# Scan kernel: GpSimd in place of ScalarE keeps the state columns, and two VectorE steps move between the scans

### What does this kernel compute?

```python
x = layernorm(x + mamba(x))
x = layernorm(x + channel_mix(x))

def mamba(x):
    u, z = split(x @ in_w.T)
    u = silu(causal_conv(u))
    dt, B = split(u @ x_proj_w.T)              # 1 and 16 columns
    delta = softplus(dt * dt_w + dt_b)         # 2048 channels
    # A = -exp(A_param), 2048 x 16
    h = exp(A * delta) * h + delta * B         # A = -exp(A_param); step by step in time
    y = sum_n(h * B)
    return ((y + u * D) * silu(z)) @ out_w.T + out_b
```

### What was edited?

The copy of the last columns leaves ScalarE and goes to GpSimd, ahead of its product of the odd pair; the scans wait for GpSimd's semaphore in place of ScalarE's. On VectorE the product with delta goes from behind the second scan pair to behind the third, and the gate from inside the third pair to inside the fourth. On TensorE the sums of pairs 6 and 7, the `u * D` matmul and the exponents of the third to sixth pair that the slot serves go some way back among the projections. In slot 12 of a chunk the silus come behind the last exp.

```diff
@@ tensor_program, each slot
+            next_e(0)
+            upto(0.03)
             if 1 <= g <= TILES:
                 state_sum(g - 1, 6)
-            next_e(0)
             upto(0.05)
+            next_e(1)
+            upto(0.12)
             if 1 <= g <= TILES:
                 state_sum(g - 1, 7)
-            upto(0.1)
-            next_e(1)
-            upto(0.17)
+            upto(0.18)
+            next_e(2)
+            upto(0.26)
             if 1 <= g <= TILES:
                 skip(g - 1)
-            upto(0.18)
-            next_e(2)
             upto(0.28)
             next_e(3)
-            upto(0.3)
+            upto(0.34)
             given += held
             if live(c):
                 state_sum(g, 0)
-            upto(0.32)
+            upto(0.36)
             if live(c):
                 state_sum(g, 1)
-            upto(0.4)
+            upto(0.42)
+            next_e(4)
+            upto(0.44)
             if live(c):
                 state_sum(g, 2)
-            next_e(4)
@@ scalar_program, decay(P)
             act.activation(flat(dec_of(P)), p_e[:], AF.Exp).then_inc(a_exp, 1)
-            if P % 2 == 0 and 4 <= P and P - 4 < LAST * KE * NP:
-                keep_state(P - 4)
-
-        def keep_state(P):
-            w.wait_ge(v_scan, 2 * P + 4)
-            i, j = P % 4, P // NP % KE * N + P % NP * 2
-            act.activation(s_state[:, j:j + 4], s_hall[:, i:i + 2, :, TC - 1].rearrange("p a b -> p (a b)"),
-                           AF.Copy).then_inc(a_state, 1)
@@ scalar_program, each slot
-            if 6 <= m <= 12:
+            if 6 <= m <= 11:
                 silus()
             exp(7)
...
-            if 1 <= m <= 5:
+            if 1 <= m <= 5 or m == 12:
                 silus()
@@ vector_program, scans(g, p, both)
                 w.wait_ge(g_hb, P - 3)
-                w.wait_ge(a_state, min(P // 2 - 1, LAST * KE * NP // 2))
+                w.wait_ge(g_state, min(P // 2 - 1, LAST * KE * NP // 2))
@@ vector_program, each slot, behind scans(g, 1)
-            if 1 <= g <= TILES:
-                times_delta(g - 1)
             if on:
                 scans(g, 2, (0,))
             if early:
                 mixes(c, m, 0, 1)
+            if on:
+                scans(g, 2, (1,))
+            if 1 <= g <= TILES:
+                times_delta(g - 1)
+            if on:
+                scans(g, 3, (0,))
             if 1 <= g <= TILES:
                 gate(g - 1)
             if on:
-                scans(g, 2, (1,))
+                scans(g, 3, (1,))
             if not early:
                 mixes(c, m, 0, 0)
...
-            if on:
-                scans(g, 3)
             if not early:
                 mixes(c, m, 0, 1)
@@ gpsimd_program
+        def keep_state(P):
+            i, j = P % 4, P // NP % KE * N + P % NP * 2
+            pool.tensor_copy(out=s_state[:, j:j + 4].rearrange("p (a b) -> p a b", a=2),
+                             in_=s_hall[:, i:i + 2, :, TC - 1]).then_inc(g_state, 1)
+
         def times_h(g, p):
             P = g * NP + p
             w.wait_ge(*readout("xb", g // KE))
             w.wait_ge(v_scan, 2 * P + 2)
+            if P % 2 and g < LAST * KE:
+                keep_state(P - 1)
             if P >= 3:
                 w.wait_ge(pe_sum, P - 2)
```

More of the change, by code:

```diff
@@ L256, in build_program @@
     a_ltail = sem("a_ltail")
-    a_state = sem("a_state")
     a_brep = sem("a_brep")
@@ L286, in build_program @@
     g_split = sem("g_split")
+    g_state = sem("g_state")
     g_hb = sem("g_hb")
```

### Where does the old version spend its time?

The page is one execution under the profiler, slowest core; times in us unless marked ns, Lnnn a source line. Parts: engine busy times, 40 slices in busy tenths (PEclk is TensorE's granted clock), DMA queues, the critical chain, the costliest instruction groups (busy, mean ns, idle before and its releaser), DMA issues.

```text
span 3248.2 us, 51371 instructions; the slowest of 8 cores (3220.5 to 3248.2 us)
## 1 busy us (share of the span) xinstructions
PE 2589.4 (80%) x12640; PEld 1269.3 (39%) x12640; DVE 2868.4 (88%) x2956; ACT 2423.7 (75%) x3828; POOL 2695.0 (83%) x1220
## 2 busy tenths in 40 slices
PE   6457767878887888878888888888888888867786
PEld 2112223433443344433443334433444334432365
DVE  5567888899989999899999999999999999988874
ACT  3546765688877887688877888788877888766745
POOL 1678998889888998899989898989889898988850
PEclk9667877999999999999999999999999999977898
DMA  7778766755485555755566555755466555663450
GB/s 152 183 168 166 185 143 181 201 156 167 142 214 177 176 149 162 201 176 161 157 197 185 169 160 161 218 168 173 142 214 176 172 157 163 199 181 114 127 184 27
DMA packets 417841, 544.39 MB, mean 168 GB/s; under 512 B 45937, under 2 KB 334606, under 8 KB 412626
## 3 DMA queue, kind: packets, MB, share of 16 engines
q1 hardware_dynamic: 404690, 513.76, 53.3%
q0 software_dynamic: 12864, 27.34, 6.1%
HBM read 406.31 MB, written 176.69 MB: 179 GB/s over the span
## 4 chain that ended last, share of the span: by engine, by line
DVE 23%; PE 23%; issue 19%; POOL 14%; ACT 11%; DMA 7%; SPq 2%; DVEq 1%; ACTq 0%; POOLq 0%
DVE s_hall L1327 20%; PE p_d L651 14%; POOL s_hb L1526 10%; PE p_Y L651 5%; ACT s_dec L971 4%; POOL s_sp L1517 4%; PE p_e L651 3%; DMA dl_rows<-s_sp 2%; ACT L971 2%; DMA s_wb<-wout_bf 1%; DVE s_mix L1398 1%; DMA s_wx<-wx_bf 1%; SPq L432 1%; DVE s_stat L1375 1%; ACT L1052 1%
## 5 line engine op out<-in xcount | busy, mean ns | idle before, releaser
L1526 POOL TENSOR_TENSOR s_hb<-s_hall,s_brep 128x1024 fp32r<-128x1024 f32 x1024 | 2396.8, 2365 | 318.2 <-DVE s_hall L1327 255.6
L1327 DVE TENSOR_TENSOR_SCAN s_hall<-s_dec,s_state,p_B 128x512 f32<-128x512 f32 x2048 | 2454.8, 1258 | 125.1 <-ACT s_dec L971 62.0
L971 ACT ACTIVATE s_dec<-p_e 128x1024 f32<-128x1024 f32 x1024 | 1045.7, 1021 | 522.3 <-PE p_e L651 496.8
L651 PE MATMUL p_Y<-s_hb,s_sel 128*128 128x512 f32 x2048 | 823.1, 491 | 220.5 <-POOL s_hb L1526 217.5
L651 PE MATMUL p_e<-s_x,s_wx 64*128 64x512 bf16 x2048 | 425.4, 407 | 280.3 <-ACT s_dec L971 210.5
L651 PEld LDWEIGHTS p_Y<-s_hb,s_sel 128*128 128x128 f32 x2048 | 368.4, 209 | 428.4 <-issue 398.0
L651 PEld LDWEIGHTS p_e<-s_x,s_wx 64*128 64x128 bf16 x2048 | 113.6, 93 | 684.2 <-issue 684.2
L1517 POOL TENSOR_TENSOR s_sp<-s_f,s_sp 128x1026 bf16<-128x1026 f32 x128 | 272.4, 2128 | 97.5 <-ACT s_sp L1009 93.2
L651 PE MATMUL p_d<-s_xbf,s_wz 128*128 128x512 bf16 x1024 | 302.2, 397 | 0.7 <-DVE s_mix L1398 0.2
L651 PE MATMUL p_d<-s_xbf,s_win 128*128 128x512 bf16 x896 | 267.7, 403 | 4.3 <-ACT s_u L1045 2.8
L971 ACT ACT_TABLE_LOAD x128 | 164.2, 1283 | 48.0 <-PE p_e L651 43.1
(11 more groups left out here) (126 smaller groups left out, 2753.2 us busy)
## 6 DMA issues: line engine op xcount, KB each, us to landing
s_x<-dl_rows SPq DMA_DIRECT2D x512, 256.0 KB, 4.7
dl_rows<-s_sp SPq DMA_DIRECT2D x128, 512.0 KB, 3.0
dl_rows<-s_sp SPq DMA_DIRECT2D x256, 256.0 KB, 3.5
s_wz<-win_bf SPq DMA_DIRECT2D x128, 256.0 KB, 6.0
s_wx<-wx_bf SPq DMA_DIRECT2D x128, 256.0 KB, 4.9
s_win<-win_bf SPq DMA_DIRECT2D x112, 256.0 KB, 4.3
s_wb<-wout_bf SPq DMA_DIRECT2D x15, 1024.0 KB, 7.8
s_wkb<-wv_bf SPq DMA_DIRECT2D x30, 512.0 KB, 6.1
```

The source lines that it names most:

```text
L651: return pe.matmul(out, lhsT, rhs, start=first, stop=last, skip_group_check=True)
L971: act.activation(flat(dec_of(P)), p_e[:], AF.Exp).then_inc(a_exp, 1)
L1327: dve.tensor_tensor_scan(out=h_of(g, p)[:, j, :], data0=dec_of(P)[:, j, :], data1=p_B[:], initial=s_state[:, i:i + 1], op0=OP.mult, op1=OP ...
L1526: pool.tensor_tensor(out=s_hb[P % 3][:], in0=h_of(g, p)[:], in1=s_brep[g // KE % 2][:].unsqueeze(1).to_broadcast([128, 2, TC]), op=OP.mult ...
```

### How fast was the old version?

| | before |
|---|---|
| median of 3 timed runs | 3242.99 us (3239.28 to 3340.49) |
| profiled execution, its own time | 3249.79 us |
| its span, slowest core | 3248.2 us (all cores 3220.5 to 3248.2) |
| VectorE (DVE) busy | 2868.4 us, 88% |
| GpSimd (POOL) busy | 2695.0 us, 83% |
| TensorE (PE) busy | 2589.4 us, 80% |
| ScalarE (ACT) busy | 2423.7 us, 75% |
| chain that ended last, by engine | DVE 23%, PE 23%, issue 19%, POOL 14%, ACT 11%, DMA 7% |

### Did it help?

Run time went up by 2.0%.

The changed kernel took 3300.05, 3305.57 and 3310.59 us; executions in which one die ran at a lower clock are left out here and below (of this kernel one, 3460.85 us). The kernel before took 3239.28 and 3242.99 us beside it. The ratio to the kernel before is 1.0198, with a 95% interval of 1.0157 to 1.0239: the change costs 2%, some 64 us. The profiled execution has 3300.05 us and a span of 3298.5 us on its slowest core.

A forecast was written before the change was run, and what follows sets the result against it. The prediction took VectorE as the bound, with GpSimd nearly so once VectorE waits less. From 3243 us it took 130 us of VectorE waits and added 67 us of GpSimd copies: 3180 us, range 3125 to 3240 us.

The forecast's parts named there:

- VectorE's waits go away, I keep 130 us: VectorE ahead of product with delta, gate and in scans: most of 178.8 us of waits goes, 130 us counted as gain.
- the two bounds: Where the change acts, VectorE and GpSimd run almost without pause, filling 88% and 83% of the span with their smaller work.
- 448 copies at 150 ns, 67 us, all of it counted: On GpSimd: 448 last-column copies, estimated 150 ns each, add 67 us, all counted because GpSimd is then nearly the bound.
- The strongest way to the slower side: On GpSimd: a copy costs 500 ns, not 150, so 224 us and 3337 us; slower by over 2% had chance 0.06.

### Why was the prediction wrong?

**The main cause of the 2%** is a step that the prediction never mentioned. (A slot is the program's share for one tile of 128 channels; a chunk of 512 steps has 16, numbered 0 to 15.) The text on the change names two VectorE steps that move, the product with delta and the gate. The diff moves a third: the first channel-mix step of a slot goes from behind the third scan pair to behind the fourth, 2.4 us later. In the slots 8 to 11 TensorE's first key projection writes the result buffer (bank) that this step frees, and in slot 8 it also reads what the step makes. TensorE takes its matmuls in order, so it stood 2.1 to 2.5 us in each of these four slots, and waited for mix steps 58.0 us in all against 4.9 before. With this step alone put back the changed kernel took 1.0017 of the time before (0.9971 to 1.0062) in place of 1.0198; with this step alone moved, the kernel before took 1.0141. In six chunks the four slots took 537.5 us before, 592.7 changed, 538.7 with the step back, 588.3 with the step alone late.

**"VectorE's waits go away, I keep 130 us"**: the step that failed in the sum. It took 130 us off for three waits of VectorE: for the last sums of the tile ahead of the product with delta, ahead of the gate, and for the kept last columns in the scans. Of their 178.8 us, 92.2 us stayed (39.9 + 42.8 + 9.5), so 86.6 went; and a wait that the sum left out, that of the scans for ScalarE's exps, grew by 145.1 us, from 62.0 to 207.1. All of VectorE's pauses ahead of scans, product and gate were 255.5 us before (125.1 + 90.6 + 39.8) and 309.0 after (225.9 + 40.2 + 42.9). Part of it remains with the mix step back: 88.2 us gone, 120.6 us come on the profiled core and about 100 on the others. The prediction took VectorE and GpSimd as the two bounds and each wait as removable by itself. But sums, exponents and projections stand in one stream on TensorE, and a pause in it delays them all. When the product with delta is later, everything that TensorE has behind the `u * D` matmul can be later too: with the change made but TensorE's order left as it was, TensorE waited 205.9 us for the product, VectorE waited 327.3 us for exps, and the kernel took 1.0519 of the time before. The changed order of TensorE repairs 3.2% of this; it is not the cause of the loss but the condition on which the later product is bearable.

By the Trainium skill, "PSUM — Partial Sum Buffer", Engine vs sequencer instructions, matmuls start and complete in program order. The timeline agrees: sums whose product was ready stood behind a key projection that waited 2.09 us.

**"448 copies at 150 ns, 67 us, all of it counted"**: a copy took 189 ns and all took 84.5 us, so the term was some 20% low, but the time does not follow it. The copies moved to GpSimd and nothing else changed made the kernel take 1.0033 of the time before (1.0006 to 1.0060), about 11 us more; with the changed orders and the mix step back, taking them off GpSimd again brought nothing (1.0049 against 1.0017). The strongest way to the slower side, named as a copy of 500 ns, was the wrong one.

**What the prediction had right** shows only in part of the kernel. In the slots 12 to 15 and 0 the changed kernel takes 691.6 us in six chunks against 717.8, and its first chunk 361.6 us against 380.4. Slot 12, where the silus were also moved and the mix step is not late, fell from 24.2 to 21.9 us; some 0.7 of that is a mix step that now stands ahead of the product with delta and counts to slot 11. I did not separate the silus from the rest there.

**Open**: why the slots 1 to 7 stay some 42 us longer in six chunks even with the mix step back. The trace has TensorE waiting 345.9 us for ScalarE ahead of exponents (210.5 before), and ScalarE waiting 100.8 us for the input projection (39.7 before). That fits exponents which come earlier in TensorE's order than ScalarE can take them, so that the projection behind them, and then ScalarE, are late. But the new order cannot be all of it. The five kernels with the later product and gate took 1016.0 to 1041.8 us in these slots, the longest two of them with TensorE's old order; the three with both in their old place took 974.8 to 979.3. And with the copies back on ScalarE these slots still took 1016.0 us, so the copies are not it. What the five have in common is the later product and gate (slot 12's silus lie outside), which cost there in either order of TensorE. By which waits is argued and not shown: the later product by itself, and TensorE's new order by itself, were not tried.

### What carries over to other kernels?

List every instruction that the diff moves, not only those that its title names, and ask for each who reads it and what stands behind that reader. In an engine that takes its work in order, a wait is paid by all that follows: here 2.1 to 2.5 us ahead of one projection delayed sums, products and exps, and each of the four slots became 1.4 to 3.2 us longer. And a wait that is removed counts only where nothing else would have ended a little later: before the change, the slots 8 to 11 had VectorE busy for 97% of their time, so they had little to give and everything to lose.

### What was not expected of the hardware?

A pause of 2.1 us in a TensorE that had run at the full granted clock was followed by 4 us at 0.56 and 0.59, and a pair of exponent matmuls took 0.61 us there in place of 0.39. But it was not so each time. On the eight cores of the changed kernel TensorE made 192 such pauses of 2.1 to 2.5 us in the slots 8 to 11 of six chunks. In 88 of these slots the clock fell; in the other 104 it stayed at 1.00. In chunk 5 of the profiled core it never fell. The pause of slot 8 there, as long as the one above, lies in the first two of these 2 us stretches (us, busy us of PE, PEld, DVE, ACT and POOL, then the granted clock):

```profile
2239.00:2241.00 2.00, 1.00 (x5) 0.19 (x3) 1.69 (x2) 1.74 (x6) 0.47 (x1) 1.00 0.29 83
2241.00:2243.00 2.00, 0.91 (x5) 0.53 (x6) 2.00 (x4) 1.80 (x4) 0.19 (x1) 1.00 0.76 270
2243.00:2245.00 2.00, 2.00 (x11) 0.91 (x11) 2.00 (x3) 0.33 (x2) 1.71 (x1) 1.00 0.88 186
```

That tells the two costs of a pause apart. In chunk 5 the four slots had the same 9.1 us of waiting for the mix step as in the others and took 96.2 us; in the other five chunks they took 98.9 to 99.6 us at a mean clock of 0.97, and before the change 89.5 to 89.7 us at 1.00. So of the 55.2 us that these slots lost in six chunks, 15.5 us came with the lower clock, and some 40 us would be there without it. The other cores agree: over all eight, 96.2 us in the three chunks without a fall of the clock, 98.8 to 99.7 in the 43 with two.
